# Tickets for the first mixture of experts: rows gathered per block, results scattered to token order

### What does this kernel compute?

```python
# L0 feed-forward, two layer norms, then the first mixture: 8 experts, each token takes 2
logits = flat_x @ Wr
top_vals, top_idx = jax.lax.top_k(logits, 2)
rw = jax.nn.softmax(top_vals)
combine = sum(rw[..., None] * one_hot(top_idx, 8), axis=1)
h = silu(einsum('nc,ech->neh', flat_x, Wg)) * einsum('nc,ech->neh', flat_x, Wu)
eo = einsum('neh,ehc->nec', h, Wd) * 12 ** -0.5
x = _layernorm(x + einsum('ne,nec->nc', combine, eo))
# L1: a gated linear recurrence along the sequence
x = _layernorm(x + _L1_attn_ref(x, W_hg, b_hg, W_out, b_out, h0))
# then cross attention, a second mixture (capacity 512 rows for each expert), and a last layer norm
```

### What was edited?

The feed-forward stage scatters tickets of 4 bytes (row number, plus 8192 for the second pick) instead of rows, and SyncE writes the normalised rows twice, once for each pick, into a linear table. Each block of the gated experts loads its 128 tickets, gathers its rows from the table by an indirect transfer on GpSimd three blocks ahead (four row buffers instead of two), and scatters its results by the same tickets, so that they lie in token order. The recurrence loads both picks of a group by one plain transfer of 512 KB on SyncE. The plan no longer computes `source` and no longer writes blank rows behind each expert; both ticket lists are filled with an out-of-range number in the constants stage. ScalarE no longer waits for the scatters in the two routing stages. The bias rows are multiplied from 128 partitions, 125 of them zero, instead of 3. The core of the diff:

```diff
-        self.rows = self.sb("rows", [3, len(ROW_NAMES), D], BF16)
-        self.ones_b = self.sb("ones_b", [3, P], BF16)
+        self.rows = self.sb("rows", [P, len(ROW_NAMES), D], BF16)
+        self.ones_b = self.sb("ones_b", [P, P], BF16)
...
-        row = row if n == 1 else row.unsqueeze(1).to_broadcast([3, n, D])
+        row = row if n == 1 else row.unsqueeze(1).to_broadcast([P, n, D])
...
+                sp.wait_ge(nobody_ready, 1)
+                for t in tickets:
+                    sp.dma_start(t.rearrange("(p r) d -> p (r d)", p=P), nobody[:, 0:t.shape[0] // P]).then_inc(emptied, 16)
+                sp.wait_ge(rows_cleared, 1)
...
+                dve.memset(core.rows[:, :, :], 0.0).then_inc(rows_cleared, 1)
+                dve.memset(nobody[:, :], NOBODY).then_inc(nobody_ready, 1)
...
                 def normalised(m, q):
                     for j in range(2):
-                        if pair_exists(m - 1):
-                            router.wait_sent(act, m, q, j)
                         norm[j].on_scalar(act, 2 * m + q, res[j], router.rows[q][j])
...
-                what = self.ticket[q][j][:, c:c + 1] if self.tickets else self.rows[q][j][:, t * P:(t + 1) * P]
                 pool.indirect_dma_start(array, bass.IndirectOffsetOnAxis(ap=self.index[q][j][:, k, t:t + 1].bitcast(U32), axis=0),
-                                        what, None, **bounds).then_inc(self.sent[q][j], 16)
+                                        self.ticket[q][j][:, c:c + 1], None, **bounds).then_inc(self.sent[q][j], 16)
...
+                def table_rows(G):
+                    for j in range(2):
+                        g = 2 * G + j
+                        at = g * GC if isinstance(g, int) else sp.snap(g * GC)
+                        sp.wait_ge(kept, g + 1)
+                        sp.dma_start(row_table.rearrange("(k p n) d -> p k (n d)", k=2, p=P)[:, :, bass.ds(at, GC)],
+                                     core.X[:, bass.ds(at, GC)].unsqueeze(1).to_broadcast([P, 2, GC])).then_inc(tabled, 16)
+
+                def more(sp, G):
+                    load_more(sp, G)
+                    if not isinstance(G, int):
+                        table_rows(G - 2)
...
-                            if pair_exists(last[0] - 1):
-                                router.wait_sent(act, last[0], last[1], j)
...
-                for e in range(E):
-                    count = sp.value_load(counts[0:1, e:e + 1], min_val=0, max_val=B * S)
-                    sp.dma_start(dispatched[bass.ds(count + e * R, P), :], zeros[:, :]).then_inc(zeroed, 16)
-                sp.dma_start(second_in.rearrange("(p r) d -> p (r d)", p=P), nobody[:, :]).then_inc(zeroed, 16)
-                sp.wait_ge(zeroed, 16 * (E + 1))
...
-                dve.tensor_scalar(plan["source"][:, :, :], router.place[:, :, :], float(E * R), None, ALU.add).then_inc(step, 1)
-                n = 14
-                for e in range(1, E):
-                    i = e % 2
-                    dve.tensor_scalar(extra[i][:, :, :], router.place[:, :, :], float((e - E) * R), rise[:, e:e + 1], ALU.is_ge,
-                                      ALU.mult).then_inc(step, 1)
-                    n += 1
-                    wait_for(n)
-                    dve.tensor_tensor(plan["source"][:, :, :], plan["source"][:, :, :], extra[i][:, :, :], ALU.add).then_inc(step, 1)
-                    n += 1
-
+                n = 13
...
+    AHEAD, XS = 3, 4
...
-                        if u >= 2 or again(G):
-                            sp.wait_ge(x_turned, b - 1)
-                        sp.dma_start(xs[u % 2][:, :], dispatched[bass.ds(row, P), :]).then_inc(x_loaded[u % 2], 16)
+                        if again(G):
+                            sp.wait_ge(stored[u % 2], 16 * (UNROLL // 2 * (G - 1) + u // 2 + 1))
+                            sp.sem_inc(listing, 1)
+                        sp.dma_start(ticket[u][:, :], dispatched[bass.ds(row, P), :]).then_inc(ticket_loaded[u], 16)
 
                 bodies(sp, body)
 
             @block.gpsimd
             def _(pool):
+                def fetch(G, u):
+                    G, u = G + u // UNROLL, u % UNROLL
+                    b = UNROLL * G + u
+                    pool.wait_ge(ticket_loaded[u], 16 * (G + 1))
+                    if not isinstance(b, int) or b >= XS:
+                        pool.wait_ge(x_turned, b - XS + 1)
+                    pool.sem_inc(fetching, 1)
+                    pool.indirect_dma_start(xs[u % XS][:, :], None, row_table,
+                                            bass.IndirectOffsetOnAxis(ap=ticket[u][:, :].bitcast(U32), axis=0),
+                                            bounds_check=row_table.shape[0] - 1, oob_is_err=False).then_inc(x_loaded[u % XS], 16)
+
+                def give_back(G, u):
+                    pool.wait_ge(y_ready, UNROLL * G + u + 1)
+                    pool.sem_inc(storing, 1)
+                    pool.indirect_dma_start(returned, bass.IndirectOffsetOnAxis(ap=ticket[u % UNROLL][:, :].bitcast(U32), axis=0),
+                                            y[u % 2][:, :], None, bounds_check=returned.shape[0] - 1,
+                                            oob_is_err=False).then_inc(stored[u % 2], 16)
+
                 def body(G):
-                    for u in range(UNROLL):
-                        b = UNROLL * G + u
-                        pool.wait_ge(y_ready, b + 1)
-                        pool.sem_inc(storing, 1)
-                        pool.dma_start(computed[bass.ds(b * P, P), :], y[u % 2][:, :]).then_inc(stored[u % 2], 16)
-
+                    for u in steps(G):
+                        if u + AHEAD < UNROLL or not is_final(G):
+                            fetch(G, u + AHEAD)
+                        if runs(G, u - LAG):
+                            give_back(G, u - LAG)
+
+                pool.wait_ge(blank, 1)
+                for u in range(AHEAD):
+                    fetch(0, u)
...
-                    pe.transpose(x_bank[:, 0:P], xs[u % 2][:, :], core.ident[:, :]).then_inc(x_turned, 1)
+                    pe.transpose(x_bank[:, 0:P], xs[u % XS][:, :], core.ident[:, :]).then_inc(x_turned, 1)
...
-    def fetch(self, pool, g, j, picks=(0, 1)):
-        pool.wait_ge(self.listed, g + 1)
-        pool.sem_inc(self.fetching, 1)
-        for k in picks:
-            for t in range(TG):
-                c = TG * k + t
-                pool.indirect_dma_start(self.rows[j][:, k, t * D:(t + 1) * D], None, self.computed,
-                                        bass.IndirectOffsetOnAxis(ap=self.index[j][:, c:c + 1].bitcast(U32), axis=0),
-                                        bounds_check=self.computed.shape[0] - 1, oob_is_err=False).then_inc(self.got[j], 16)
+
+    def load(self, sp, G, j):
+
+        g = 2 * G + j
+        at = g * GC if isinstance(g, int) else sp.snap(g * GC)
+        if again(G):
+            sp.wait_ge(self.used, g - 1)
+        sp.dma_start(self.rows[j][:, :, :], self.by_pick[:, :, bass.ds(at, GC)]).then_inc(self.got[j], 16)
+
+    def load_all(self, sp):
+        for j in range(2):
+            self.load(sp, 0, j)
+        with sp.Fori(1, NG // 2) as G:
+            for j in range(2):
+                self.load(sp, G, j)
...
-        dve.wait_ge(self.got[j], 16 * 2 * TG * (G + 1))
+        dve.wait_ge(self.got[j], 16 * (G + 1))
...
+                picks.load_all(sp)
...
-                        if exists(G + 2):
-                            gather.fetch(pool, 2 * G + 4, 0, picks=(j,))
                     if again(G):
                         finish(G - 1)
-                    if exists(G + 2):
-                        gather.fetch(pool, 2 * G + 5, 1)
...
-        first_in = nc.dram_tensor("first_in", (E * REGION, D), F32, kind="Internal").ap()
-        first_out = nc.dram_tensor("first_out", (NBLK * P, D), F32, kind="Internal").ap()
+        first_in = nc.dram_tensor("first_in", (E * REGION, 1), I32, kind="Internal").ap()
+        first_rows = nc.dram_tensor("first_rows", (2 * B * S, D), F32, kind="Internal").ap()
+        first_out = nc.dram_tensor("first_out", (2 * B * S, D), F32, kind="Internal").ap()
```

More of the change, by code:

```diff
@@ L112, in put_row, with load_constants @@
         n, row = to.shape[1] // D, self.rows[:, ROW_NAMES.index(name), :]
-        row = row if n == 1 else row.unsqueeze(1).to_broadcast([3, n, D])
+        row = row if n == 1 else row.unsqueeze(1).to_broadcast([P, n, D])
         return pe.matmul(to, self.ones_b[:, :], row, start=True, stop=False, skip_group_check=True)
-def load_constants(core):
+def load_constants(core, tickets):
     nc, dram = core.nc, core.dram
     loaded, made, split, placed = core.sem("const_loaded"), core.sem("const_made"), core.sem("row_split"), core.sem("row_placed")
-    rows_loaded, n = core.sem("rows_loaded"), len(ROW_NAMES) * D
+    rows_loaded, rows_cleared, n = core.sem("rows_loaded"), core.sem("rows_cleared"), len(ROW_NAMES) * D
+    nobody_ready, emptied = core.sem("nobody_ready"), core.sem("emptied")
```

(128 more changed lines are left out.)

### What did one profiled run look like?

The page is one execution under the profiler, slowest core; times in us unless marked ns, Lnnn a source line. Parts: engine busy times, 40 slices in busy tenths (PEclk is TensorE's granted clock), DMA queues, the critical chain, the costliest instruction groups (busy, mean ns, idle before and its releaser), DMA issues. The chain is left out here.

```text
span 2627.3 us, 47383 instructions
## 1 busy us (share of the span) xinstructions
PE 2038.1 (78%) x15352; PEld 1370.5 (52%) x15353; DVE 1276.7 (49%) x4279; ACT 1073.0 (41%) x1943; POOL 699.3 (27%) x828
## 2 busy tenths in 40 slices
PE   6999996999997978774199999992454599994750
PEld 3777664666665765553166666661222355542430
DVE  4666664666666864555322222222676433331128
ACT  3555553555552433332133333332556354352113
POOL 0000000000000112666211111115775125345542
PEclk9999998999998868776599999996677698896885
DMA  3111101111102103220111111111110222110225
GB/s 122 33 36 36 36 17 54 45 36 41 38 15 76 55 19 101 74 74 32 33 37 38 38 39 38 38 36 42 38 34 24 71 81 73 49 49 9 73 76 156
DMA packets 127678, 132.24 MB, mean 50 GB/s; under 512 B 59110, under 2 KB 87121, under 8 KB 127322
## 3 DMA queue, kind: packets, MB, share of 16 engines
q1 hardware_dynamic: 106588, 97.81, 12.4%
q0 software_dynamic: 18688, 28.97, 3.7%
q10 hardware_dynamic: 2304, 4.20, 0.4%
HBM read 61.57 MB, written 36.78 MB: 37 GB/s over the span
## 5 line engine op out<-in xcount | busy, mean ns | idle before, releaser
L2020 DVE COPY gated_y<-psum 128x128 f32<-128x128 f32 x136 | 39.7, 292 | 342.7 <-PE psum L1971 342.7
L2002 ACT ACTIVATE gated_hT<-psum 128x512 f32<-128x512 f32 x136 | 81.2, 597 | 291.5 <-PE psum L1961 291.5
L1931 POOL DMA_DIRECT2D first_out<-gated_y x136 | 73.2, 538 | 427.7 <-DVE gated_y L2020 422.0
L1535 POOL DMA_INDIRECT second_in<-second_ticket,second_index x128 | 124.9, 976 | 145.4 <-DVE second_index L1524 105.2
L1955 PE MATMUL psum<-first_e_wg,gated_xT 128*128 x272 | 149.6, 632 | 16.6 <-ACT gated_xT L1994 8.5
L1535 POOL DMA_INDIRECT first_in<-first_rows,first_index x128 | 129.1, 1009 | 95.1 <-DVE first_index L1524 55.6
L2054 POOL DMA_INDIRECT recurrence_gather_rows<-first_out,recurrence_gather_index x128 | 135.0, 1055 | 52.5 <-issue 46.7
L1971 PE MATMUL psum<-first_e_wd,gated_hT 128*128 x1088 | 144.9, 276 | 1.0 <-DVE gated_y L2020 0.6
L1956 PE MATMUL psum<-first_e_wu,gated_xT 128*128 x272 | 140.0, 596 | 0.0
L1971 PEld LDWEIGHTS psum<-first_e_wd,gated_hT 128*128 128x128 f32 x1088 | 132.1, 192 | 2.1 <-issue 1.6
L2168 PE MATMUL psum<-ident,recurrence_xs 128*128 128x128 f32 x64 | 17.8, 433 | 144.2 <-DVE recurrence_res L2266 73.8
(11 more groups left out here) (421 smaller groups left out, 5129.9 us busy)
## 6 DMA issues: line engine op xcount, KB each, us to landing
gated_xs<-first_in SPq DMA_DIRECT2D x136, 64.0 KB, 1.8
first_out<-gated_y POOLq DMA_DIRECT2D x136, 64.0 KB, 1.8
returned<-context_zeros SPq DMA_DIRECT2D x16, 512.0 KB, 5.8
last_rows<-returned SPq DMA_DIRECT2D x16, 512.0 KB, 4.4
strided_cT<-in_ctx_last SPq DMA_DIRECT2D x16, 320.0 KB, 3.3
rotary_xs<-in_x SPq DMA_DIRECT2D x16, 256.0 KB, 2.9
X<-in_x SPq DMA_DIRECT2D x1, 4096.0 KB, 15.1
rotary_kT<-rotary_k_flat SPq DMA_DIRECT2D x64, 64.0 KB, 1.9
```

Of the source, the lines that this page charges most:

```text
L1535: pool.indirect_dma_start(array, bass.IndirectOffsetOnAxis(ap=self.index[q][j][:, k, t:t + 1].bitcast(U32), axis=0), what, None, **bounds) ...
L1931: pool.dma_start(computed[bass.ds(b * P, P), :], y[u % 2][:, :]).then_inc(stored[u % 2], 16)
L2002: act.activation(hT[(u - 1) % 2][:, :, :].rearrange("p k q -> p (k q)"), turn_bank[(u - 1) % 2], ACT.Copy)\
```

### How long did it take before?

| what | value |
|---|---|
| median of 3 runs | 2624.19 us (2623.98 to 2624.75) |
| the profiled execution | 2628.95 us, span 2627.3 us |
| PE, DVE, ACT, POOL busy in the span | 78%, 49%, 41%, 27% |
| last scatter of the feed-forward stage; first operation of the plan | 1280.38 us; 1285.79 us |
| plan: number of the block's expert ready; first transpose of the gated experts | 1298.29 us; 1306.24 us |
| one of seven dependent pairs for `source` in the plan | 0.27 and 0.29 us |
| last store of the gated experts; first gather of the recurrence | 1781.70 us; 1788.07 us |
| first sum of the recurrence begins | 1799.93 us |
| an indirect transfer on POOL in the recurrence: busy, and gap to the next | 1.00 and 0.30 us |
| row gather in the recurrence; row scatter in the feed-forward: issue to landing | 2.6 us; 2.2 us |
| plain load of a block; plain store of a block: issue to landing | 1.8 us; 1.8 us |

### Faster or slower?

Change in run time: -3.6%.

The changed kernel takes 2531.09 us (median; 2530.34 to 2533.89) against 2624.47 us (2623.98 to 2630.61) for the kernel before: ratio 0.9641, 95% interval 0.9626 to 0.9655. The profiled executions have spans of 2627.3 and 2529.0 us, a difference of 98.3 us; the medians differ by 93.4.

| stretch | before | after | difference |
|---|---|---|---|
| start to the first copy of the self attention | 411.6 | 412.3 | +0.7 |
| self attention, to the second load of the strided stage's loop | 400.7 | 384.6 | -16.1 |
| strided cross attention, to the same load of the feed-forward | 180.0 | 170.0 | -10.0 |
| feed-forward and routing, to the first operation of the plan | 293.5 | 296.2 | +2.7 |
| plan, to the first copied rows of the gated experts | 20.9 | 20.9 | 0.0 |

A forecast was written before the change was run, and what follows sets the result against it. It took the gated experts as bound by TensorE and the recurrence by GpSimd's gathers. Sum: 2624 - 70 (recurrence) - 4 (plan) + 4 (added costs), about 2554 us, range 2535 to 2583.

The forecast's parts named there:

- main term: Recurrence: taking all gathers off GpSimd there ends nearly all of VectorE's 76.3 us wait, about 70 us saved.
- Recurrence: Loop falls onto VectorE's own work, near 21 to 22 us for a pair of groups against some 29; about 70 saved.
- the way in: Recurrence, ahead of its loop: the first sum should start several us earlier.
- new small waits: Recurrence: some 6 us taken off VectorE's 76 us of waits, leaving about 70 us saved.
- Bias rows: Bias-row matmuls: on 128 partitions they stream as many columns; no time for them in the sum.
- Plan: Plan ahead of the first block: seven dependent pairs fewer on VectorE, about 4 us saved.
- Gated experts: Gather and scatter per block, about 2 x 1.3 us on GpSimd, fit TensorE's 3.3 us; stage length unchanged.
- main rival: Gated experts: GpSimd limits the 136 blocks, 0.7 us more each, adding 95 us, about 2650 us; slower given 0.04.
- a later start: Gated experts: start some 3 us later, since the first ticket load and gather follow each other.
- Routing: Routing stage: ticket scatters cost GpSimd what row scatters cost, 976 ns, so routing stays.
- Constants: Constants stage: costs 1 us more.
- terms the prediction let cancel: Outside the recurrence's 70 us, the sum took off 4 us and added 4 us.

### Why was the prediction right in its main term and wrong in its sum?

**The main cause.** Most of the gain, some 76 of 93 us, comes from the recurrence, where 128 indirect gathers on GpSimd stood between the powers of the norms (small GpSimd operations that each layer norm waits for). With plain loads in the recurrence put into the old kernel alone it took 2549.86 us against 2625.56 us, and the stage fell from 294.5 to 216.7 us, as under the whole change. The second part, 26.7 us, comes from the bias rows: with these on 128 partitions alone the old kernel took 2598.85 us. The rest of the ticket scheme gave back some 14 us: the whole change without the new bias rows gained 62.0 us, where plain loads alone had gained 75.7.

**Recurrence: right mechanism, term too small.** The prediction said that GpSimd's gathers set the recurrence, that VectorE would be the next limit at 21 to 22 us for a pair of groups, and that about 70 us would be saved. The loop's period went from 28.6 to 21.3 us and VectorE is busy 23 of 25 us. Its 21 to 22 us do not follow from VectorE's busy time that it cites: 16.1 of 25 us, over a period of 28.6, is 18.4 us. The stage gained 77.8 us. The part that was sized too small is the way in. The prediction had the first sum of the gathered rows start several us earlier, and it does: 5.8 instead of 13.1 us after the stage's first load. But 16 gathers stood ahead of the first norm's power, which began 21.8 us after the first load and now begins after 9.9 us, and 21 more ahead of the first scan, which came 60.1 us after the first load and now comes after 33.5 us: 27 us, not several. The prediction also took 6 us off for new small waits; VectorE's wait for the plain loads is 0.9 us.

**Bias rows: the step that failed.** The prediction said that bias rows on 128 partitions stream as many columns as on 3, and took their effect for nothing. The columns are indeed the same: the median matmul takes 304 ns either way. But the cost was not in the matmul. The weight load ahead of it stood in the open with 3 rows: its idle time "issue" in the profile was 30.9 us in 78 places, 25.9 us of it in the self attention, and 2.7 us in 9 places with 128. The wait was in the list for the old kernel and belonged to TensorE, which was busy 99 of 100 us in the middle of the self attention. Undone in the new kernel, the bias rows cost 32.5 us (2563.57 us). The prediction's range began at 2535 us, and 2531.09 us lies under it. This term is by far the largest miss: without it the new kernel is at 2563.57 us, inside the range. As the measured time is only 3.9 us under the range, the 7.8 us more in the recurrence would have sufficed too.

The runs with 64 and 96 rows tell what kind of cost it is: 2559.71 us with 64 rows and 2535.38 us with 96. The Trainium skill, in "TensorEngine Tiling (Array Packing)", section "Tiling Modes", lists modes of 32, 64 and 128 rows and says that changing the mode drains TensorE. By that rule, if the rows that a matmul spans set its mode, a bias row of 3 or of 64 rows between neighbours of 128 changes the mode, and one of 96 rows does not; the traces agree, with the wait of 0.42 us ahead of the 3-row and the 64-row load in the self attention and none ahead of the 96-row one. No run shows the drain itself, only that the 3-row load starts as the matmuls before it end, and the 128-row load under them.

The self attention has such changes of its own, which the change left alone: behind the 64-row loads for its scores comes a 128-row load for the mask, and it waits as often and as long before as after. Before (440 to 790 us), then after (440 to 775 us; total, times, longest):

```profile
PEld psum L482 <- issue: 20.2, 61, 0.3
```
```profile
PEld psum L491 <- issue: 20.2, 61, 0.3
```

**Plan: right.** The prediction set seven dependent pairs fewer on VectorE, about 4 us, against some 3 us for a ticket load and a gather in a row. From the plan's first operation to the first block's load it is 18.5 us before and 14.7 after, and from there to the first copied rows 2.4 and 6.2 us; together 20.9 us both times.

**Gated experts: right that TensorE stays the limit, slightly off in length.** The prediction's main rival had GpSimd become the limit of the 136 blocks, at 2650 us. GpSimd is busy 12.05 of 20 us there, and TensorE 19.68. The stage still grew by 5.5 us, where none but a later start was expected: from the first copied rows to the last result it is 474.1 us before and 476.0 us after, and from the last transfer's issue to the next stage's first load 5.2 us before (a plain store) and 8.5 us after (a scatter).

**Routing: GpSimd's time as said, the end of the stage missed.** The prediction had the routing stage stay as it was. A scatter of tickets takes GpSimd 1009 ns on average, as one of rows did, and the loop is as long as before. But from the last scatter's issue to the plan's first operation it is 5.4 us for rows and 9.9 us for tickets; with the bias rows alone, and so rows still scattered, it is 5.4 us again, and with the tickets and bias rows on 3 partitions 9.6 us. The prediction put nothing in for the end of this stage or of the gated one.

**Constants: right.** For clearing the bias rows and the ticket lists +1 us was expected, and it is +0.7.

**Sum.** Expected 2554 us, measured 2531.09: 22.9 us too much. Two savings were missing from the sum: 32.5 us for the bias rows, which stood at nothing in it, and 5.7 us in the recurrence (75.7 with plain loads alone, against 70). One cost was missing: 13.7 us for the rest of the ticket scheme, whose terms the prediction let cancel. Together these make 24.5 us, the 22.9 within 1.6. The bias rows were worth 26.7 us in the old kernel and 32.5 us in the new one; why more there was not settled.

### What carries over to other kernels?

Indirect transfers cost GpSimd some 1.0 us and a gap of 0.3 in every stage here, so move them out of a stage where GpSimd's small operations feed the chain, into one whose limit is another engine; 272 of them fitted beside 136 blocks bound by TensorE. When a matmul's row count is changed, do not look only at its duration: look at the idle time before its weight load and at the rows of its neighbours, and pad a thin operand with zeros to 96 or 128 rows if the neighbours span 128. And price the way into a stage by itself, not only its loop.

### What had not been expected of the hardware

- In the self attention a weight load of 3 rows between loads of 128 rows waits 0.42 us, of 64 rows 0.42 us too, of 96 or 128 rows not at all; 64 bias rows in one stage and 64 in four others made 26.7 us. The recurrence, with 16 of them, gained nothing by it (294.5 us either way): the gathers on GpSimd were its limit.
- The last scatters of the feed-forward stage hold up its end longer with tickets, 4 bytes for each of 128 rows, than with rows of 512 bytes: 9.9 us against 5.4 us from the last issue to the next stage. Before, then after:

```profile
1280.38 0.97 POOL L1535 DMA_INDIRECT first_in<-first_rows,first_index  x1 [0.30 <-issue]
1285.79 0.28 SPq L1778 DMA_DIRECT2D plan_number<-in_number  x1
```
```profile
1253.16 0.97 POOL L1543 DMA_INDIRECT first_in<-first_ticket,first_index  x1 [0.30 <-issue]
1263.08 0.26 SPq L1796 DMA_DIRECT2D plan_number<-in_number  x1
```

It is the landing that is late: the last of these scatters is reported done 6.7 us after its issue with tickets and 2.2 us with rows, and from there the next stage starts 3.2 us later both times. The new writes of the row table are not the cause, as they are done by 1234 us, 29 us before the next stage. Nor is it the size alone: in the second mixture, where tickets of the same size are scattered in both kernels, the last lands 2.1 us after its issue and the next stage starts 5.3 us after it, before and after. Why those of the first mixture land late is open; the same end took between 7.1 us (bias rows on 96 partitions) and 10.0 us (on 64) in the runs with tickets.
- At the end of the gated experts the last scatter lands 2.1 us after its issue too, and yet the next stage starts 8.5 us after the issue, against 5.2 us with a plain store. What fills the rest is open.
- In the strided stage, in stretches of 50 us that start 38 and 88 us after its loop's load, TensorE was granted 0.93 and 0.85 of full speed before, 1.00 and 0.94 after, 0.94 and 0.91 with the bias rows alone, and 0.90 and 0.92 in the changed kernel with bias rows on 3 partitions. The waits named above make up 7.2 of the 8.7 us that the bias rows alone gave there; whether the clock gave the rest is not settled.
